# VectorE reciprocal in place of ScalarE's logarithm and exponential for the softmax denominators

**Profile.** How to read it: one execution, slowest core, us unless ns; L and a number is a source line. 1 busy time by engine, 2 the same in 40 slices (tenths; PEclk the granted TensorE clock), 3 DMA queues, 4 the chain that set the end, 5 groups by cost and what they waited for, 6 DMA issues and landing times.

```text
span 986.6 us, 23885 instructions; the slowest of 8 cores (983.4 to 986.6 us)
## 1 busy us (share of the span) xinstructions
PE 934.9 (95%) x8172; PEld 650.9 (66%) x8172; DVE 552.5 (56%) x1161; ACT 604.2 (61%) x1005; POOL 65.7 (7%) x113
## 2 busy tenths in 40 slices
PE   4899999999999998999999999999999999999995
PEld 1343555555555555443787888888888888888884
DVE  4449888887999997789995024042240422404214
ACT  1347999999999999788532443524435244352442
POOL 4000111111222211100000000000000000000000
PEclk9999999999999999999999999999999999999998
DMA  9931555555788859853483001010010000101002
GB/s 130 169 108 45 162 170 160 147 166 156 231 246 231 251 163 314 223 206 109 171 274 112 2 12 34 1 34 12 12 33 2 33 13 12 33 2 34 12 12 76
DMA packets 44548, 106.43 MB, mean 108 GB/s; under 512 B 6480, under 2 KB 22096, under 8 KB 44048
## 3 DMA queue, kind: packets, MB, share of 16 engines
q0 software_dynamic: 15504, 52.96, 21.0%
q1 hardware_dynamic: 28928, 51.94, 16.8%
HBM read 97.54 MB, written 8.39 MB: 107 GB/s over the span
## 4 chain that ended last, share of the span: by engine, by line
PE 73%; ACT 10%; issue 6%; DVE 6%; DMA 4%; POOL 0%; ACTq 0%; DVEq 0%; SPq 0%; POOLq 0%
PE RING L850 18%; PE RING L825 13%; PE RING L654 11%; PE OB L825 5%; PE DEN L697 5%; PE OB L689 4%; ACT PT L943 3%; PE DEN L825 2%; DMA XA<-xP 2%; PE RING L667 2%; PE RING L610 2%; PE RING L636 2%; ACT HH L1003 2%; PE RING L770 1%; DMA STG<-wPRr 1%
## 5 line engine op out<-in xcount | busy, mean ns | idle before, releaser
L850 PE MATMUL RING<-HH,RTP 128*128 128x256 bf16 x1952 | 225.0, 273 | 2.6 <-ACT HH L1003 2.6
L943 ACT ACTIVATE PT<-RING 128x1024 bf16<-128x1024 f32 (+1 forms) x227 | 216.7, 1010 | 3.5 <-PE RING L654 2.0
L850 PEld LDWEIGHTS RING<-HH,RTP 128*128 128x128 bf16 x1952 | 189.6, 98 | 31.8 <-issue 9.7
L654 PE MATMUL RING<-QK 96*64 96x512 bf16 (+7 forms) x1280 | 199.7, 351 | 8.4 <-DVE QKS L1170 1.1
L825 PE MATMUL RING<-XA,RTF 128*128 128x256 bf16 x1376 | 160.1, 273 | 0.4 <-ACT HH L1003 0.4
L654 PEld LDWEIGHTS RING<-QK 96*64 96x64 bf16 (+1 forms) x1280 | 85.2, 108 | 104.7 <-issue 81.0
L825 PEld LDWEIGHTS RING<-XA,RTF 128*128 128x128 bf16 x1376 | 132.0, 98 | 21.3 <-issue 5.1
L1003 ACT ACTIVATE HH<-RING,BFCS,SML 128x256 bf16<-128x256 f32 x172 | 84.0, 572 | 88.8 <-PE RING L836 45.1
L1189 DVE TENSOR_SCALAR PT<-PT 128x1024 bf16<-128x1024 bf16 (+3 forms) x288 | 106.1, 378 | 31.1 <-ACT PT L943 23.9
L697 PE MATMUL DEN<-PT,ONES 128*64 128x512 bf16 (+3 forms) x640 | 114.2, 346 | 2.9 <-ACT RD L897 2.9
L689 PE MATMUL OB<-PT,VP 128*64 128x512 bf16 (+3 forms) x640 | 114.0, 346 | 0.5 <-DVE PT L1189 0.4
(11 more groups left out here) (202 smaller groups left out, 1110.2 us busy)
## 6 DMA issues: line engine op xcount, KB each, us to landing
STG<-wFCr POOLq DMA_DIRECT2D x32, 512.0 KB, 4.4
STG<-wPRr POOLq DMA_DIRECT2D x32, 512.0 KB, 5.6
QX<-wFCr SPq DMA_DIRECT2D x20, 512.0 KB, 6.1
STG<-wPRr SPq DMA_DIRECT2D x20, 512.0 KB, 5.1
XR<-xP POOLq DMA_DIRECT2D x16, 512.0 KB, 7.8
QK<-QKS SPq DMA_DIRECT2D x112, 64.0 KB, 3.5
out<-OST SPq DMA_DIRECT2D x56, 128.0 KB, 1.9
STG<-wFCr SPq DMA_DIRECT2D x12, 512.0 KB, 8.6
```

Source lines behind the costliest of these rows:

```text
L654: mm = e.matmul(BK[ring(j, half)][64 * hf:64 * hf + 64, at:at + ext], KH[c % 2][i][0:rows, 128 * kt + 64 * hf:128 * kt + 64 * hf + 64], QH ...
L850: e.matmul(dnb(t, dc), RTP[dc][:, 128 * f:128 * f + 128], HH[:, TC * f:TC * f + TC], start=(f == 0), stop=False)
L943: e.activation(heads2(pt, 0, ext), heads2(RING[:, 512 * lo:512 * lo + 1024], 0, ext), AF.Exp, scale=ISQ).then_inc(s_exp, 1)
```

**Timings so far.**

| what | value |
|---|---|
| time, median of 3 runs | 987.42 us (986.93 to 1065.28) |
| the profiled execution | 988.17 us, span 986.6 us |
| busy over the span: PE, ACT, DVE, POOL | 95%, 61%, 56%, 7% |
| chain that ended last | PE 73%, ACT 10%, issue 6%, DVE 6%, DMA 4% |
| attention stage | from about 78 to 402 us |
| busy from 100 to 400 us (eight windows added) | PE 285.9 us, ACT 316.1 us, DVE 260.0 us |
| granted clock, 100 to 400 us | 1.00 |

**Task.**

```python
Q = jnp.concatenate([Qc, Qr], axis=-1)       # 16 heads, 64 + 32 wide
K = jnp.concatenate([Kc, Kr], axis=-1)
scores = jnp.einsum('bhqd,bhkd->bhqk', Q, K)
scores = jnp.clip(scores, -80.0, 80.0)
scores = jnp.where(causal, scores, -jnp.inf)
weights = jax.nn.softmax(scores / jnp.sqrt(jnp.float32(d_qk)), axis=-1)
attn = jnp.einsum('bhqk,bhkd->bhqd', weights, V)
...
x = _layernorm(x + attn.transpose(0, 2, 1, 3).reshape(B, S, N_HEADS * D_H) @ W_O)
x = _layernorm(x + ffn(x))                   # absmax of W_fc and W_proj sets their scales
```

**Patch.** VectorE takes the reciprocal of DEN in one instruction, between the previous block's clips, and ScalarE's logarithm and exponential go. The multiplication with OB follows one unit later, as it follows one unit after the exponential before. The attend step of TensorE is split: a block's first unit forms only its values product, and its ones-matmuls come with those of the unit after it. The waits for DEN are now for the reciprocal.

```diff
--- before.py
+++ after.py
@@ -90,9 +90,8 @@
 
 
 
-LN_AT = {block_end(n) + LAG: n for n in range(4 * NPAIR)}
-EXP_AT = {g + 1: n for g, n in LN_AT.items()}
-NORM_AT = {g + 2: n for g, n in LN_AT.items()}
+RECIP_AT = {block_end(n) + LAG: n for n in range(4 * NPAIR)}
+NORM_AT = {g + 1: n for g, n in RECIP_AT.items()}
 
 
 
@@ -281,7 +280,6 @@
     s_clip = sem("s_clip")
     s_exp = sem("s_exp")
     s_pv = sem("s_pv")
-    s_dln = sem("s_dln")
     s_rd = sem("s_rd")
     s_nrm = sem("s_nrm")
     d_ax = [sem("d_ax%d" % i) for i in range(4)]
@@ -671,11 +669,13 @@
                 mm.then_inc(s_prd, 1)
 
 
-        def attend(g):
+        def place(g):
             c, u = g // NU, g % NU
             qb = TILES[u][0]
-            n = 4 * c + qb
-            first, last = u == 0 or TILES[u - 1][0] < qb, u + 1 == QB_END[qb]
+            return c, u, qb, 4 * c + qb, u in FIRST_OF, u + 1 == QB_END[qb]
+
+        def values(g):
+            c, u, qb, n, first, last = place(g)
             if g == 0:
                 left(e, (5, 6, 7))
             if first and n >= 2:
@@ -689,8 +689,12 @@
                     e.matmul(OB[n % 2][64 * i:64 * i + 64, lq:lq + ext], VP[:, o:o + 64],
                              PTB[g % NPT][:, 512 * i + at:512 * i + at + ext],
                              start=first, stop=last and kt == kts[-1])
+
+        def sum_up(g):
+            c, u, qb, n, first, last = place(g)
+            kts = TILES[u][1]
             if first and n:
-                e.wait_ge(s_dln, n)
+                e.wait_ge(s_rd, n)
             for kt, qlo, ext, at in parts(u):
                 lq = qlo - 512 * qb
                 for i in range(2):
@@ -698,6 +702,15 @@
                                   PTB[g % NPT][:, 512 * i + at:512 * i + at + ext],
                                   start=first, stop=last and kt == kts[-1])
             mm.then_inc(s_pv, 1)
+
+
+        def attend(g):
+            values(g)
+            if g and g % NU in FIRST_OF:
+                return
+            if g > 1 and (g - 1) % NU in FIRST_OF:
+                sum_up(g - 1)
+            sum_up(g)
 
         e.wait_ge(s_zero, 4)
         e.wait_ge(s_ones, 1)
@@ -734,7 +747,7 @@
             bank = 4 + 2 * (nb % 2)
             if ds == 0:
                 if nb == 0:
-                    e.wait_ge(s_dln, 4 * NPAIR)
+                    e.wait_ge(s_rd, 4 * NPAIR)
                 elif nb == 1:
                     e.wait_ge(s_nrm, 4 * NPAIR)
                 else:
@@ -890,17 +903,6 @@
 
     def act(e):
 
-        def logarithm(n):
-            e.wait_ge(s_pv, block_end(n) + 1)
-            if n >= 2:
-                e.wait_ge(s_nrm, n - 1)
-            e.activation(RD[n % 2][:, :], DEN[:, 0:512], AF.Ln).then_inc(s_dln, 1)
-
-        def reciprocal(n):
-            e.wait_ge(s_dln, n + 1)
-            e.activation(RD[n % 2][:, :], RD[n % 2][:, :], AF.Exp, scale=-1.0).then_inc(s_rd, 1)
-
-
         def mean_square(nb):
             e.wait_ge(s_st1, 8 * nb + 8)
             if nb >= 2:
@@ -946,16 +948,10 @@
                     e.activation(pt[:, 0:ext], BK[4][:, 0:ext], AF.Exp, scale=ISQ)
                     e.activation(pt[:, 512:512 + ext], BK[0][:, 0:ext], AF.Exp,
                                  scale=ISQ).then_inc(s_exp, 1)
-                if a in LN_AT:
-                    logarithm(LN_AT[a])
-                if a in EXP_AT:
-                    reciprocal(EXP_AT[a])
             elif kind == "next":
                 to = staged(e, a, nb)
                 e.wait_ge(s_prd, 8 * a + 2 * nb - 7)
                 e.copy(to[:, 0:512], BK[ring(j, 0)][:, 0:512]).then_inc(s_qcp, 1)
-        logarithm(4 * NPAIR - 1)
-        reciprocal(4 * NPAIR - 1)
 
 
 
@@ -1103,6 +1099,12 @@
             e.tensor_reduce(MXW[:, ci:ci + 1], STG[:, 1024 * (ci % 4):1024 * (ci % 4) + 1024],
                             AXX, ALU.max, apply_absolute_value=True).then_inc(s_ax, 1)
 
+        def reciprocal(n):
+            e.wait_ge(s_pv, block_end(n) + 1)
+            if n >= 2:
+                e.wait_ge(s_nrm, n - 1)
+            e.reciprocal(RD[n % 2][:, :], DEN[:, 0:512]).then_inc(s_rd, 1)
+
         def normalise(n):
             c, qb = n // 4, n % 4
             e.wait_ge(s_rd, n + 1)
@@ -1180,6 +1182,8 @@
             pt = PTB[g % NPT]
             if g in NORM_AT:
                 normalise(NORM_AT[g])
+            if g in RECIP_AT:
+                reciprocal(RECIP_AT[g])
             e.wait_ge(s_exp, g + 1)
             if lo:
                 e.scalar_tensor_tensor(heads2(pt, 0, lo), heads2(pt, 0, lo), LO,
@@ -1207,6 +1211,7 @@
                 integers(k)
             if g >= NG - 14 and g % 2 == 0:
                 round_piece(EARLY + (g - NG + 14) // 2)
+        reciprocal(4 * NPAIR - 1)
         normalise(4 * NPAIR - 1)
```

**Effect.** New time over old: 1.102, so slower.

The changed kernel takes 1088 us where the one before takes 987 us: the ratio is 1.102, with a 95% interval of 1.099 to 1.105. It is slower by 10%.

The account below looks back on a forecast made before the run. The prediction took ScalarE as the limit before and VectorE after the change: 32 reciprocals at 3.7 us add 118 us, 74 us beyond VectorE's idle time, so 987 + 74, about 1061 us, range 1018 to 1102.

Parts of the forecast that it names:

- VectorE becomes the limit: Stage from about 78 to 402 us: VectorE's 32 reciprocals add 118 us, 74 us beyond its idle time, making it the limit.
- The price of the reciprocal: One 128 x 512 reciprocal on VectorE out of PSUM: estimated at 3.3 to 4.4 us, counted at 3.7.
- VectorE's idle time absorbs 44 us of it: In the stage, VectorE's about 44 us of idle time take part of the reciprocals' 118 us, leaving 74 us.
- Putting off the first ones-matmuls by a unit: On TensorE: gives some 0.9 us more before DEN is needed, hiding part of each reciprocal's latency, none of its occupancy.
- ScalarE sets the pace before the change: From about 78 to 402 us ScalarE, busy 39.7 of 40 us, was the limiting engine, and TensorE followed it.
- the strongest way to a faster kernel: The reciprocal is a plain pass of 0.68 us and the kernel ends near 967 us; faster by over 2% had 0.13.
- the later part of the stage: Second half of the stage under a 0.68 us plain pass: VectorE's 38 take on 2.5 more, gaining almost nothing.
- The relief of ScalarE: Logarithm and exponential leave ScalarE: some 1.2 us a block, 38 us over 32 blocks, buying nothing once VectorE limits.

**Why the direction and the range held, and which steps failed.**

The main cause: one reciprocal of 128 x 512 takes 3352 ns on VectorE, against 683 ns for a plain pass of the same shape. There are 32 of them in a stage where VectorE had only 42 us to spare in 304. With a copy put in the reciprocal's place and all else kept, the kernel took 986.7 us; with the reciprocal it takes 1088. The length acts in two ways: VectorE has more work (361.9 us) than the stage was long (304), and TensorE waits for the one bank of denominators until the reciprocal has been taken. With ScalarE copying the bank away first, the wait was gone and the kernel took 1046 us, so some 42 us of the loss are the wait, and some 59 us the work. Counted on VectorE, 32 x (3352 - 683) ns = 85 us of the 101 are the reciprocal's additional occupancy, and the other 16 to 17 us are idle time of VectorE, which was 24.8 us in the stretch with the copy and is 41.5 us with the reciprocal.

- **That VectorE becomes the limit and the kernel slower: right.** From the first reading of the denominators to the last product VectorE's work grew by 100.0 us and the stretch by 99.3 us, and ScalarE's relief bought nothing that could be seen.
- **The price of the reciprocal: within the estimate, in part by luck.** It was put at 3.3 to 4.4 us and counted at 3.7, between a plain pass and the 16 ns by which a one-element reciprocal exceeds a one-element tensor-scalar (151 against 135 ns), taken 512 times. It is 3.35 us, so the term for 32 of them was 118 us and measured 107. The extra cost is (3352 - 683) / 512 = 5.2 ns an element, a third of those 16 ns. These bounds left anything from 0.7 to over 8 us, and no row led to the narrower 3.3 to 4.4. The Trainium skill, "VectorE: DVE Perf Modes", section "First, the fixed hardware budget", says that reciprocal runs an iterative divide with a repeat count of 8. The trace agrees in kind: a pass is 4.9 times as long as a plain one.
- **That VectorE's idle time absorbs 44 us of it: wrong, the step that failed.** The prediction took 44 us of idle time off 118 and added 74. The idle time went from 42.2 to 41.5 us: nothing was absorbed. The reason is the single bank of denominators. TensorE waits for the reciprocal (68.4 us over 31 blocks), ScalarE for TensorE's scores (93.8 us of idle time before its wide exponentials), and then VectorE for ScalarE. When ScalarE copied the bank away first, so that TensorE waited for the copy and not for the reciprocal, VectorE's idle time fell to 7.0 us and the kernel took 1046 us. That is the kernel to which a sum by occupancy alone applies. With the measured price, that sum is 987 + 107 - 44 = 1050 us; the 38 us by which the kernel is above it are the step that failed. The overcounted price (11 us) hid part of it. Even at the highest price allowed, 4.4 us, the prediction's sum was 1083 us, below the measured 1088 at a price of 3.35: the range, up to 1102, held by its margin and not by the sum.
- **The clock was left out.** Over the stretch the granted clock was 0.92, against 1.00 before. Behind one stall of 2.41 us it was 0.57 to 0.58 for 4 us and then 1.00 again; behind another of 2.54 us it stayed at 1.00. It fell behind about half of the 31 waits. With matmuls that add zeros put ahead of these waits, it was 1.00 on average and the kernel took 1068 us, some 20 us less, though in 8 blocks the added matmuls outlasted the wait. Part of the 42 us of the wait for the bank may be such slow matmuls. By "TensorE: Matmul & The Clock Gate" of the Trainium skill, section "Why this matters for your kernels", long enough idle gaps between bursts of matmuls bring the engine back to its lower clock. The trace agrees in that the clock fell only behind gaps, but the length of the gap alone did not decide it here.
- **Putting off the first ones-matmuls by a unit: right in kind.** It was said to hide part of each reciprocal's latency, some 0.9 us, and none of its occupancy. With the matmuls in their old place the kernel took 1099 us, so it is worth some 11 us, 0.4 us for each of 31 blocks, at the same work for VectorE.
- **That ScalarE sets the pace before the change: wrong.** It was busy for 39.7 of 40 us, but with its exponential over the denominators left out, 14 us of its busy time, the kernel before ran only 5 us faster. The chain that ended last in the kernel before, from 150 to 250 us, ran over TensorE for 93% of the time. With the plain pass instead of the reciprocal, which the prediction took for the strongest way to a faster kernel and priced at 967 us, it took 986.7. TensorE's matmuls per 40 us rose from 366 to 375 or 376 in both runs, and no further, which points at its own limit. In the later part of the stage VectorE stood at 39.0 of 40 us with the plain pass, and TensorE passed 357 matmuls where it had passed 370: this part, which was said to gain almost nothing, lost. The relief of ScalarE, put at 38 us, was 28 us of its busy time in that run (297.7 to 269.6 us). Had the reciprocal been cheap, the change would have gained 0.3%, not 2%.

What stays open: how the 42 us of the wait for the bank and the 20 us of the clock overlap, since no run had both the copy and the filled stalls, and with the copy the clock was still 0.96; why the clock fell behind some stalls and not behind others; and how much of the wait is due to what VectorE does ahead of a reciprocal. With the reduces for the weights' maxima cut to a sixteenth, TensorE's wait fell from 68.4 to 48.9 us and the kernel took 1046 us, so a part of it is. Whether the 42 us for the copy hold any cost of the copy itself was not measured either.

**What to carry to other kernels.**

Do not count on an engine's idle time to absorb new work if an engine that feeds it waits for that work. Here 107 us of work met 42 us of idle time and used none of it, while the same work behind a copy that freed the bank used nearly all. Before moving an operation to a less busy engine, look for its price at its size, and test which engine limits by leaving work out: one that is 99% busy gave back 5 us of 14. If a long operation has to read a PSUM bank that is wanted again, try to copy the bank out first, on an engine that has time. Here that was worth 42 us, though the kernel stayed 6% slower than the one before.

**What the runs showed of the hardware.**

- VectorE's reciprocal of 128 x 512 in f32 takes 3352 ns from PSUM and 3340 ns from SBUF, where a copy takes 683 ns and ScalarE's logarithm and exponential take 653 and 697 ns (medians). The Trainium skill, "ScalarE: Activation LUTs", section "What it computes", recommends VectorE's reciprocal over ScalarE's Reciprocal function, which has accuracy issues. No run here used that function; ScalarE's logarithm and exponential together take less than half the time of VectorE's reciprocal.
- Behind a TensorE stall of 2.41 us the granted clock was 0.57 to 0.58 over the next 4 us, and behind another of 2.54 us it stayed at 1.00. Matmuls with zero weights, added to a bank in use ahead of the stalls, brought the mean from 0.92 to 1.00, with one dip left.
